# Self attention scores: the order of 64 small matmuls over the four row groups of TensorE

**Profile.** The page is one execution under the profiler, slowest core; times in us unless marked ns, Lnnn a source line. Parts: engine busy times, 40 slices in busy tenths (PEclk is TensorE's granted clock), DMA queues, the critical chain, the costliest instruction groups (busy, mean ns, idle before and its releaser), DMA issues.

```text
span 1930.3 us, 38062 instructions
## 1 busy us (share of the span) xinstructions
PE 1860.5 (96%) x15364; PEld 1614.3 (84%) x15364; DVE 966.5 (50%) x1506; ACT 834.3 (43%) x2793; POOL 174.0 (9%) x267
## 2 busy tenths in 40 slices
PE   5999999999999999689999999999979999999999
PEld 4888888888888888588899899989968888888887
DVE  3655555555555555534444444454544544454443
ACT  4455555555555555547344344434432222222221
POOL 1000000000000000011010001001011110111100
PEclk9999999999999999789898988999889999999999
DMA  4011111111111111240100010010010111011000
GB/s 176 7 45 44 45 45 45 45 45 45 45 45 45 45 45 67 88 193 24 39 28 22 22 43 22 22 38 27 12 68 27 44 44 44 1 44 43 22 23 22
DMA packets 39453, 86.60 MB, mean 45 GB/s; under 512 B 4768, under 2 KB 4896, under 8 KB 38048
## 3 DMA queue, kind: packets, MB, share of 16 engines
q1 hardware_dynamic: 39328, 84.77, 12.3%
HBM read 59.58 MB, written 25.17 MB: 44 GB/s over the span
## 4 chain that ended last, share of the span: by engine, by line
PE 94%; ACT 3%; DVE 2%; issue 1%; DMA 0%; SPq 0%; POOL 0%; DVEq 0%; ACTq 0%
PE project L316 48%; PE project L1498 12%; PE scores L556 6%; PE scores L1088 5%; PE scores L1512 3%; PE scores L1514 3%; PE probs_t_psum L1514 3%; PE probs_t_psum L1512 3%; PE probs_t_psum L566 3%; PE probs_t_psum L1098 2%; PE attended_t L583 2%; PE attended_t L1117 1%; ACT self_probs L368 1%; PE attended_t L976 1%; PE project L529 1%; PE project L1057 1%
## 5 line engine op out<-in xcount | busy, mean ns | idle before, releaser
L1498 PE MATMUL project<-ff_xt,w_ternary 128*128 128x512 f32 x1024 | 255.9, 392 | 1.7 <-DVE ff_xt L988 1.7
L1547 ACT ACTIVATE hidden<-project,b_sb 128x512 f32<-128x512 f32 x128 | 88.3, 690 | 325.3 <-PE project L1498 324.0
L1498 PEld LDWEIGHTS project<-ff_xt,w_ternary 128*128 128x128 f32 x1024 | 190.1, 188 | 40.3 <-issue 1.9
L368 ACT ACTIVATE self_probs<-scores,exp_bias 128x64 f32<-128x64 f32 x512 | 151.7, 353 | 70.6 <-DVE exp_bias L360 70.6
L1572 DVE CAST hidden_hi<-hidden 128x512 fp32r<-128x512 f32 x128 | 56.7, 443 | 229.8 <-ACT hidden L1547 228.9
L316 PE MATMUL project<-self_xt_hi,self_w_hi 128*128 128x256 f32 x512 | 155.4, 303 | 1.7 <-DVE self_xt_lo L1299 1.7
L316 PE MATMUL project<-self_xt_lo,self_w_hi 128*128 128x256 f32 x512 | 151.3, 296 | 0.0
L316 PE MATMUL project<-self_xt_hi,self_w_lo 128*128 128x256 f32 x512 | 150.3, 294 | 0.0
L368 ACT ACTIVATE cross_scores_probs<-cross_scores_probs,exp_bias 128x128 f32<-128x128 f32 x256 | 99.1, 394 | 88.7 <-DVE exp_bias L360 88.7
L556 PE MATMUL scores<-cross_k_t,q_pad 128*128 128x128 f32 x1024 | 127.0, 277 | 3.6 <-issue 2.2
L556 PEld LDWEIGHTS scores<-cross_k_t,q_pad 128*128 128x128 f32 x1024 | 120.5, 192 | 10.4 <-issue 4.6
(11 more groups left out here) (151 smaller groups left out, 4364.4 us busy)
## 6 DMA issues: line engine op xcount, KB each, us to landing
ctx_raw<-in_ctx SPq DMA_DIRECT2D x64, 256.0 KB, 3.8
cross_x<-in_x SPq DMA_DIRECT2D x32, 256.0 KB, 2.7
x<-cross_x SPq DMA_DIRECT2D x32, 256.0 KB, 2.1
self_x<-x SPq DMA_DIRECT2D x32, 256.0 KB, 2.9
ff_w_raw<-in_w SPq DMA_DIRECT2D x2, 4096.0 KB, 17.5
x<-self_residual SPq DMA_DIRECT2D x32, 256.0 KB, 2.1
ff_x<-x SPq DMA_DIRECT2D x32, 256.0 KB, 3.7
out<-ff_residual SPq DMA_DIRECT2D x32, 256.0 KB, 2.2
```

Of the source, the lines that this page charges most:

```text
L368: last = nc.scalar.activation(probs[:, cols], scores_in[:, cols], ACT.Exp, bias=exp_bias[:, buf, g:g + 1], scale=SCORE_SCALE, accum_out=ro ...
L1498: last = nc.tensor.matmul(PJ[m % 2][:], w1_q[:, c, cols], x_t[parity(v)][:, c, :], start=(c == 0 and x_t is fxt_hi), stop=(c == DC - 1 and ...
L1547: nc.scalar.activation(h_raw[:, m % 2, :], PJ[m % 2][:], ACT.Relu, bias=b1_sb[:, m:m + 1]).then_inc(h_relu, 1)
```

**Old kernel.**

| | us |
|---|---|
| median of 3 executions | 1931.53 (1931.42 to 1933.1) |
| span of the profiled execution | 1930.3 |
| TensorE matmuls busy | 1860.5 (96%) |
| TensorE weight loads busy | 1614.3 (84%) |
| VectorE busy | 966.5 (50%) |
| ScalarE busy | 834.3 (43%) |
| GpSimd busy | 174.0 (9%) |
| matmuls of `scores` (L1088), 2048 | busy 112.0 |
| the same, share of the chain that ended last | 5% |

**Computes.**

```python
def _L0_attn_ref(x, Wq, bq, Wk, bk, Wv, bv, Wo, bo):
    # B, S, E = 64, 64, 512; H = 16 heads of D = 32; k = min(64, S), so every score is kept
    Q, K, V = (proj(Wq, bq), proj(Wk, bk), proj(Wv, bv))
    scores = jnp.einsum('bhqd,bhkd->bhqk', Q, K) / jnp.sqrt(jnp.float32(D))
    ...
    attn = jax.nn.softmax(scores * sparse_mask, axis=-1)
    out = jnp.einsum('bhqk,bhkd->bhqd', attn, V)
    out = out.transpose(0, 2, 1, 3).reshape(B, S, E)
    return out @ Wo.T + bo

x = x + _L0_xattn_ref(_layernorm(x), ctx_1024, ctx_1024, mask, ...)
x = x + _L0_attn_ref(_layernorm(x), ...)
x = x + _L0_ffn_ref(_layernorm(x), ...)
```

**Patch.** The loop over the row groups r was outermost, in the order 0, 2, 1, 3, so 16 matmuls in a row used the same 32 partitions of operands. It becomes the innermost loop, in the order 0, 1, 2, 3. Operands, outputs, the wait in front and the signal behind stay as they are.

```diff
@@ -1079,12 +1079,12 @@
             def scores(u, t):
 
                 wait(e, G.p_ready, total(u, NT, t))
-                for r in (0, 2, 1, 3):
-                    rows, half = slice(DK * r, DK * r + DK), SEQ * (r % 2)
-                    for c in range(DC):
-                        slot = SLOT[2 * c + r // 2]
-                        for b in range(2):
-                            col = slot * P + b * SEQ
+
+                for c in range(DC):
+                    for b in range(2):
+                        for r in range(4):
+                            rows, half = slice(DK * r, DK * r + DK), SEQ * (r % 2)
+                            col = SLOT[2 * c + r // 2] * P + b * SEQ
                             last = nc.tensor.matmul(S[half:half + SEQ, col:col + SEQ],
                                                     sq_t[rows, parity(u), c, 2 * t + b, :],
                                                     sk_t[rows, parity(u), c, 2 * t + b, :],
```

**Effect.** Run time went down by 4.3%.

The kernel after takes 1846.82 us (median of 4; 1843.91 to 1847.65) against 1931.47 us before: ratio 0.9571, 95% interval 0.9542 to 0.9601. The span of its profiled execution is 1842.1 us, 88.2 us less than before's 1930.3 us, and the mean granted clock of the whole span rises from 0.963 to 0.986.

What follows compares the result with a forecast made beforehand. TensorE was taken to set the self attention stage's pace, limited by each score matmul occupying its part of the array. 1931.5 less 72 (calls) less 48 (clock) plus 5 (waits) made 1816 us; predicted 1818 us, range 1802 to 1864.

Steps and rivals of the forecast that it cites:

- A call falls from 3.33 to about 1.0 us: Self attention scores: neighbours in four row groups overlap as column groups do; 2.3 us times 32 calls, about 72 us.
- the strongest way to the other side: Scores: matmuls of different row groups into one output half don't overlap, switches cost ns, call grows half a us: 1948 us.
- A low stretch of 3.2 us follows each call and costs 1.6 us: TensorE's clock at 0.50 behind score calls: if 1 us calls no longer bring it, about 30 stretches give back 48 us.
- Little returns as waits: TensorE's waits after the change: output projection waits 0.1 to 0.3 us, under 5 us over 16 units.
- two consumers: First tile's softmax, divided 8.0 us behind its scores, TensorE coming after about 9.6; attended values' low part, 1.03 us into a call.
- The sum: Whole kernel: 1931.5 - 72 - 48 + 5 = 1816 us.
- the 5 us that were set aside for waits: Output projection behind the shorter score call: waits totalling under 5 us over 16 units, added back in the sum.
- another case, that the clock gives nothing back: Whole kernel without the clock's part of the gain: about 1864 us.

**Why the prediction held its range, and where its sum was off.**

The kernel went from 1931.47 to 1846.82 us. The main cause is that a matmul of the scores overlaps with its neighbours when they lie in other row groups of TensorE. The stage works through 16 units of two calls each, and a call is 64 such matmuls; the eleven units from the fourth to the fourteenth are alike. A call fell from 3.33 to 1.09 us with four groups in turn, and to 1.84 us when only two took turns: 52, 17 and 29 ns a matmul. That is 2.24 us in each of 32 calls, at most 72 us. Each matmul comes with a load of its weights into the same row group, and no run here parts the two, so whether matmuls overlap with one another or with the loads stays open. The second part of the gain is the clock, which no longer falls to 0.50 behind the calls. Of both together the kernel gave about 18 us back in a wait of TensorE that it had not had.

**A call falls from 3.33 to about 1.0 us, taken from the attended product, whose neighbours rotate over column groups at 0.92 us a call: right.** The time came out at 1.09 us, so the price of a call stands. With rotation in pairs, the variant with one bank and two output halves took 1.84 us a call, the variant with one half and two banks the same 1.84 us, and the kernels 1855.5 and 1854.3 us. Neither another bank nor another output half is needed for the overlap, only another row group, so the fear behind the strongest way to the other side, that groups 0 and 2 with their common output half would not overlap, was unfounded. The Trainium skill states on the page "TensorE: Matmul & The Clock Gate", under "Measured speedup vs the span model", a speedup of 3.07 for four row tiles of K = 32 at 512 columns; here, at 64 columns, 3.33 over 1.09 us is 3.06, and the trace agrees.

**A low stretch of 3.2 us follows each call and costs 1.6 us, and it goes when the call is short: right, in size too.** Its condition was only that the call be short; what it is about the call that matters stayed open. From 920 to 1300 us of the kernel after the clock is 1.00 throughout. The kernel after, with the row maxima of the second tile taken ahead of the normalisation, has no wait to speak of, so it shows the two gains alone: a unit fell from 37.54 to 29.97 us, 7.57 us, of which two calls are 4.48 us; the remaining 3.09 us are the clock's, where the forecast's two stretches of 1.6 us make 3.2. Over the eleven like units it is 34 us. In the whole stage the clock was low for 113 us before and 24 us after; half of it is 56 and 12 us, so 44 us came back, for 48 forecast. Of what is left 8.5 us are one low stretch of 17.5 us at the end of the stage, which both kernels have. What had lowered it was not the length of a run of small matmuls by itself: with every product made three times, a call of 2.96 us that had four row groups in turn was followed by a clock of 1.00, while 3.33 us of one row group at a time, with TensorE just as busy by the profile, had been followed by 0.50. Calls with gaps apart, those followed by 0.50 ran one row group at a time and put through a matmul each 52 ns; those followed by 1.00 ran two or four groups in turn, at 29 to 15 ns a matmul. Row groups and rate changed together in every run, and no new call had exactly the length of the old ones, so which property of the old calls lowered the clock is not shown.

**Little returns as waits, 0.1 to 0.3 us a unit: this step failed.** It came to 1.49 us a unit (31.46 less 29.97), 16 us over the eleven like units, and the timed difference of the two kernels is 17.9 us. The forecast checked two consumers: the division of the first tile's probabilities, 8.0 us behind its scores, against TensorE's arrival, and the low part of the attended values. Both were in time. It did not follow VectorE's program between them. There the maxima of the second tile stand behind the division, the statistics and the normalisation for a unit two further on, and that one waits for GpSimd's roots. The roots in turn stand behind two residual adds on GpSimd, which start once an earlier residual is stored: the statistics were ready at 1206.1 us, the adds done at 1207.0 us. From the maxima of the first tile to those of the second this order takes 11.4 us, while TensorE now has the second tile's scores ready 9.4 us after the first maxima (1197.88 to about 1207.3 us). The maxima therefore start 2.0 us late, ScalarE's exponentials wait for them, the key drain stands behind the exponentials, and TensorE stands 1.2 us before the first value projection, plus a slow restart. In the kernel before the same chain had 0.92 us to spare, the idle time of VectorE ahead of those maxima. From the end of the first tile's scores to that of the second's, TensorE took 13.6 us there and 9.8 us after: 2.2 us less for the call and 1.5 us less for the projections at the higher clock. That is far more than 0.92 us.

Three runs carry this. With the maxima placed ahead of the normalisation the wait went from 15.4 to 2.1 us and the time to 1828.9 us. With the order changed on GpSimd instead, the time was 1842.5 us: the roots came earlier, and a normalisation beside the residual add took 1.51 us instead of 0.55 us, so the chain kept its 11.4 us. The same exchange made in the kernel before gave 0.9986 (0.9957 to 1.0015), no difference.

**The sum.** A like unit fell by 6.08 us: 4.48 from the calls, 3.09 from the clock, less 1.49 of waiting. These units gave 66.5 us, the first three 13.1 and the last two 5.9, in all 85.5 us; the other 2.8 us of the 88.2 us by which the spans differ lie ahead of the first call, in the cross attention, and are not the change's. The forecast was 72 + 48 - 5 = 115 us, 30 more than the stage gave. About 18 of the 30 are the wait behind VectorE's order: without it, with the maxima placed first, the stage gave 103.4 us. The other 12 are the difference of two terms. The forecast took calls and clock at nearly full price in all 16 units. At 7.57 us each the five units at the two ends would have given 38 us, and with the maxima placed first they gave 20.5: there the chain of waits runs for part of the time over ScalarE's exponentials and VectorE's ternary weights, in the kernel before already. That is 17 us too many, against which stand the 5 us that were set aside for waits. The likeliest time given, 1818 us, was 29 us too low. That the range to 1864 us held the measured 1846.82 us is in part luck: its upper part had been set by another case, that the clock gives nothing back, and it took in waits that the forecast had put at under 5 us.

**What to carry to other kernels.**

Matmuls that use 32 of 128 rows should have neighbours in other row groups: compare the time of a call per matmul with that of a call which already rotates, and the difference is an estimate of the gain (here 52 against 14 ns, and 17 ns came out). When the engine that sets the pace gets faster by several us in a loop, walk every other engine's program in order from one product it consumes to the next, and not only the data's path; an idle time of 0.9 us ahead of an operation is all the slack that its whole queue has. If the gain comes short, look first for a late operation that stands behind work for a later iteration, since here its move changed no work and gave 17.9 us.

**What the hardware showed beyond that.**

- Behind 3.33 us of matmuls in one row group at a time the clock went to 0.50 for about 3.3 us, with 21 of the 22 calls between 870 and 1290 us (the exception is the call at 882.73 us), although TensorE counted as busy throughout (3.00 of 3.00 us from 1199 to 1202 us, within a call); in the kernel after and in the two with pairs, where two or four groups take turns and the calls have no gaps, it stayed at 1.00 from 920 to 1290 us.
- With GpSimd's roots placed ahead of its residual adds, a normalisation on VectorE (128 x 512, one SBUF tensor in, SBUF out) took 1.51 us when it started 0.07 us behind such an add, and 0.55 us otherwise. In the kernel after, the residual adds on GpSimd last 1748 ns on average instead of 1395 ns, now that they fall beside VectorE's division, which itself goes from 1225 to 1311 ns. The Trainium skill, page "SBUF — State Buffer", section "Who interferes with whom", says that VectorE's operations in a two-port mode, or with two inputs in SBUF against a GpSimd operation that reads SBUF, contend with it and that the one which starts first holds the port; these durations agree with it.
- With 192 matmuls and as many weight loads in one call, TensorE had gaps of 1.1 to 2.1 us booked to nothing else, after 103 to 185 of them; the queue of instruction loads moved 171 packets instead of 99. That the gaps are late instructions fits this and was not tested.
